# ViT block with a top-4 expert layer on one core: the two segments cut at other tiles, separately for the two expert stages, and half of f loaded from ScalarE's queue

## The chip, the core and the metric

One core of a Trainium2 chip runs the whole program in one launch. The metric is the device time of the execution in microseconds (us), as a median of several executions. A profile is one more execution, recorded by the hardware profiler; its span runs from the first to the last recorded instruction.

## The reference

128 images of 3x64x64 are cut into 16 patches each, embedded to D = 192, and a class token is put in front: 17 tokens per image, 2176 tokens in all. One attention block with a linear (elu+1) kernel follows, then an expert layer with two banks of 128 matrices, the feature side `f_know` and the residual side `r_know`. Only four experts per token count on either side.

```python
h = tok(x, W, b, pos);  h = concatenate([cls, h], axis=1)
h = h + attn(layernorm(h));  x2 = layernorm(h)
w_fk = topk4(softmax((x2 @ W_fk + b_fk) @ emb_fk_n.T))        # [token, 128], four are not zero
w_rk = topk4(softmax((x2 @ W_rk + b_rk) @ emb_rk_n.T))
hh  = sum_n w_fk[:, n] * (x2 @ f_know[n])      # f_know[n] is 192x128
out = h + sum_n w_rk[:, n] * (hh @ r_know[n])  # r_know[n] is 128x192
```

## The kernel before

All engines' programs are written out by hand in `vit_block`, with semaphores between them. The **front** (embedding, attention, logits, top 4) runs over NT = 19 tiles of 119 tokens (7 images). After it, everything goes by 17 tiles of 128 tokens.

The expert layer sorts by expert. For each tile, side q (0 feature, 1 residual) and k = 0..3, one indirect DMA of GpSimd writes the 128 token rows to slots in HBM (`scatter`), so that the slots of one expert lie together; after the matmuls another reads the results back (`gather`). The 17 tiles are split into two **segments** at `CUTS = (0, 9, 17)`, and each segment has slots of its own, so that one segment can be in the matmuls while GpSimd still serves the other. The four **stages** in order are FEAT[0], FEAT[1] (input `xs_d`, output `ys_d`, weights f) and REST[0], REST[1] (input `hs_d`, output `zs_d`, weights r).

A stage works in **chunks** of 512 slots, 2 units each. 8 chunks are *fixed*: block n of 32 slots belongs to expert n, and the weights stand in `W`. The others are *spare*: they take what overflows, the expert of a block is known only at run time, and its weights are first copied to a buffer. A spare chunk needs 4 **sets** of four matrices; sets go in pairs, one pair to a unit, and a pair is copied by VectorE (`beside`) or, every `share`-th one, by ScalarE (`weights`). FEAT[0] has 17 chunks, FEAT[1] 16, REST[0] 17, REST[1] 16. `ORDERS` alternates fixed and spare chunks as long as there are fixed ones.

What each engine does in a stage:
- SyncE, `experts`: loads the input of chunk c+3, stores the output of chunk c. It starts a stage when all scatters into it have landed (`x_sent`, `h_sent`). Behind FEAT[1] it loads h (1.6 MB) and the whole of r (12.6 MB).
- TensorE: `turn` transposes, `product` multiplies. ScalarE: `turned` and `product` move both results out of PSUM, and the ScalarE pairs of weights are copied between them in the same queue.
- VectorE: copies the other pairs. They are not free to run at any time: `beside(st, done, steps)` copies the share `done` of `steps` of a stage's pairs, and stands between the VectorE work on tiles, which itself waits for GpSimd's gathers. In `combine(t)` four gathered rows y become the row of h that is scattered for the residual side; in `finish(t)` four gathered rows z are added to the output.

The order of GpSimd's indirect DMAs, four of each kind per tile:
- x scatters of tiles 0 to 16, beginning in the last steps of the front;
- then, for t = 0 to 19, the scatter of h of tile t-3 (`spread_h`, waits for `combine(t-3)`) and the y gather of tile t. Ahead of the first tile of a segment stands a wait for everything that the feature stage of that segment stores (`all_stored`);
- then the z gathers of tiles 0 to 16, again with such a wait ahead of tiles 0 and 9.

G, the gathers' buffer, holds three tiles. The lower half of W gets the lower half of f in 16 small DMAs during the front. The upper half of W holds the front's small tensors, and the upper half of f is loaded there in two DMAs of 3 MB by SyncE when the front's last user is done (L405 to L409). `slots(t)` (VectorE, L871) works out the four slots of each token of a tile on both sides; `rank(t)` (TensorE) and `slack`, `SLK` give it ranks and the start of the spare blocks for each segment.

Of the kernel before, what the change touches and what calls it, by code (L numbers as in the profile page):

```python
# [16 lines left out]
NT = -(-B // IMGS)  # L17
# [8 lines left out]
CUTS = (0, 9, TILES)  # L26
NS = len(CUTS) - 1
TOKS = [(b - a) * TK for a, b in zip(CUTS, CUTS[1:])]
CHUNK = 4 * 128
FIXED = NN * BS // CHUNK  # L30
SPARES = [-(-((K * n - K) // BS * BS) // CHUNK) for n in TOKS]
CHUNKS = [FIXED + n for n in SPARES]
ROWS = [n * CHUNK for n in CHUNKS]
GROUPS = [n // 128 for n in ROWS]
ORDERS = [[c for p in zip(range(FIXED), range(FIXED, n)) for c in p] + list(range(n - FIXED, FIXED)) + list(range(2 * FIXED, n)) for n in CHUNKS]
ORDERS[0] = [0, 1] + [c for c in ORDERS[0] if c > 1]
NBLK = max(SPARES) * CHUNK // BS
# [3 lines left out]
MAXB = -(-max(TOKS) // BS)  # L41
# [39 lines left out]
def vit_block(nc, xt_d, wt_d, bias_d, wqkv_d, wproj_d, bproj_d, wmid_d, bmid_d, emb_d, f_d, r_d, const_d, out_d):  # L81
# [4 lines left out]
    with ctx:  # L86
# [10 lines left out]
        def dram(name, cols):  # L97
            return [nc.dram_tensor(f"{name}{s}", [ROWS[s], cols], f32, kind="Internal").ap() for s in range(NS)]

# [6 lines left out]
        xs_d, ys_d, zs_d = dram("xs", D), dram("ys", R), dram("zs", D)  # L106
        hs_d = [t.rearrange("r c -> (r c)")[0:n * R].rearrange("(r c) -> r c", c=R) for t, n in zip(xs_d, ROWS)]
# [14 lines left out]
        ZERO = GF[:, 0:max(ROWS) * D // 128 // ZPARTS]  # L122
        PAIR = GF[0:P, 0:2 * NT * K * K].rearrange("p (n k c) -> p n k c", n=2 * NT, k=K)
        GE = GF[:, 2 * NT * K * K:2 * NT * K * K + NS * NBLK].bitcast(bf16).rearrange("p (s n) -> p s n", s=2 * NS)
        SLK = GF[:, 1152:1152 + NS * 2 * NN].rearrange("p (s n) -> p s n", s=NS)
# [123 lines left out]
        class Stage:  # L249

            def __init__(self, n, src, dst):
# [3 lines left out]
                self.order = ORDERS[self.seg]  # L255
                self.chunks, self.units, self.sets = CHUNKS[self.seg], 2 * CHUNKS[self.seg], SPARES[self.seg] * 4
                before = [CHUNKS[i % NS] for i in range(n)]
# [7 lines left out]
                if self.rest:  # L265
                    homes = [W[:, NN * D:NN * 2 * R]]
                else:
                    homes = [ROOM[0:HC], X2[0:HC, 0:CUTS[1] if self.seg == 0 else TILES].rearrange("p t d -> p (t d)")]
# [58 lines left out]
        def seg(t):  # L327
            return sum(t >= c for c in CUTS[1:])

# [23 lines left out]
        def _(sp):  # L353
# [17 lines left out]
            def step(i, j):  # L371
# [18 lines left out]
                if not isinstance(i, int) or 0 <= t < TILES:  # L390
# [6 lines left out]
                    sp.dma_start(X2[:, ds(t, 1)].rearrange("p a d -> p (a d)"), x2_d[ds(t * TK, TK)]).then_inc(S[f"x2_in{seg(t) if isinstance(t, int) else 0}"], 16)  # L397
# [6 lines left out]

            sp.wait_ge(S["z_done"], NT)  # L405
# [407 lines left out]
        def _(dve):  # L813
# [209 lines left out]
            for t in range(EARLY + 2, CUTS[1]):  # L1023
                slots(t)
# [243 lines left out]
```

## Time and profile before

| | us |
|---|---|
| median of 3 runs (620.4 to 621.1) | 620.43 |
| the profiled execution | 619.43 |
| its span | 617.1 |

| engine | busy us | share of the span |
|---|---|---|
| TensorE, matmul | 418.4 | 68% |
| GpSimd | 361.1 | 59% |
| VectorE | 333.1 | 54% |
| ScalarE | 250.1 | 41% |

The profile's page gives busy shares over the whole span. They say little here, since the program is a row of stages with one limit each. What counts is who is waited for at the end of each stage. For this the timeline of one engine at a time (start, duration, engine, line, operation, output<-input, and in brackets the idle time before it with what ended it) and the chain of waits that ended last are of more use.

### The profile page before, as it was taken

To read this page: it belongs to the slowest core of one execution; us is meant where nothing else is said; L and a number is where in the kernel's file an instruction comes from. 1 tells how busy PE (TensorE), PEld (TensorE's weight loads), DVE (VectorE), ACT (ScalarE), POOL (GpSimd) and SP (SyncE) were. 2 spreads that over 40 slices of the span, in tenths; PEclk is the share of its full clock that TensorE was granted. 3 is DMA by queue.
4 is the path that set the end of the run, shared out by engine and by line. 5 is a ranking of instruction groups with operands and counts; after the bars stand their busy time and mean duration, and the time that the engine had idled before them with its cause. 6 is when DMAs were issued, how large, how long until landed. Compare 5 with 4: busy or idle time off the path is not lost.

```text
span 617.1 us, 16487 instructions
## 1 busy us (share of the span) xinstructions
PE 418.4 (68%) x5550; PEld 306.9 (50%) x5550; DVE 333.1 (54%) x1257; ACT 250.1 (41%) x743; POOL 361.1 (59%) x578
## 2 busy tenths in 40 slices
PE   2899999999999748369897789500277717773000
PEld 2778888888888523146665567300134403341000
DVE  2567788888888769828331844201532334671332
ACT  0434443544445210026773577400278825663000
POOL 1225354544545587777303777777777777761773
PEclk9999999999999755569997899955599968997555
DMA  7112557676774359978765678599778727894332
GB/s 222 48 37 72 168 164 256 203 256 195 252 218 119 114 144 224 253 246 249 212 214 175 180 241 243 165 416 419 270 244 269 252 103 247 277 301 157 92 96 57
DMA packets 60727, 124.56 MB, mean 202 GB/s; under 512 B 13351, under 2 KB 31317, under 8 KB 59957
## 3 DMA queue, kind: packets, MB, share of 16 engines
q1 hardware_dynamic: 46325, 88.43, 45.5%
q0 software_dynamic: 10880, 22.30, 11.9%
q10 hardware_dynamic: 3456, 12.98, 6.1%
q8 instruction: 37, 0.61, 0.4%
q14 instruction: 29, 0.24, 0.1%
HBM read 71.74 MB, written 51.94 MB: 200 GB/s over the span
## 4 chain that ended last, share of the span: by engine, by line
POOL 24%; PE 14%; issue 10%; DMA 7%; ACT 6%; DVE 3%; ACTq 1%; DVEq 0%; POOLq 0%; SPq 0%
POOL G L1161 12%; POOL xs L1157 11%; PE PB L655 9%; PE PB L633 4%; DMA zs<-ROOM 3%; ACT ROOM L344 2%; ACT XBT L769 1%; DMA G<-zs,IDX 1%; DMA xs<-X,IDX 1%; ACT H L777 1%; DMA ys<-H 1%; ACT ROOM L777 1%; DMA H<-xs 1%; ACTq L331 1%; DVE H L1120 1%
## 5 line engine op out<-in xcount | busy, mean ns | idle before, releaser
L655 PE MATMUL PB<-W,XBT 96*32 96x128 f32 (+1 forms) x2080 | 97.3, 318 | 30.1 <-ACT XBT L769 21.9
L1161 POOL DMA_INDIRECT G<-ys,IDX x68 | 66.4, 977 | 51.6 <-DMA ys<-H 31.5
L1161 POOL DMA_INDIRECT G<-zs,IDX x68 | 65.9, 969 | 35.1 <-issue 34.8
L655 PEld LDWEIGHTS PB<-W,XBT 96*32 96x32 f32 (+1 forms) x2080 | 55.4, 113 | 58.5 <-ACT XBT L769 32.1
L1157 POOL DMA_INDIRECT xs<-X,IDX x68 | 67.4, 991 | 21.5 <-issue 19.7
L1157 POOL DMA_INDIRECT xs<-HSTG,IDX x68 | 67.4, 991 | 20.7 <-issue 20.7
L769 ACT COPY XBT<-PB 96x512 f32<-96x512 f32 (+1 forms) x132 | 63.2, 479 | 32.5 <-PE PB L633 30.4
L633 PE MATMUL PB<-CST,ROOM 128*128 128x128 f32 x132 | 30.1, 315 | 58.9 <-issue 48.7
L1143 POOL TENSOR_TENSOR W<-W 119x1 f32<-119x1 f32 x38 | 8.5, 224 | 97.3 <-DVE W L946 81.7
L1120 DVE SCALAR_TENSOR_TENSOR H<-G,WT,H 128x192 f32<-128x192 f32 x68 | 28.4, 418 | 58.2 <-DMA G<-zs,IDX 56.4
L633 PE MATMUL PB<-CST,H 128*96 128x128 f32 x264 | 44.7, 296 | 20.5 <-DMA H<-xs 20.5
L344 DVE COPY ROOM<-W 96x256 f32 x140 | 32.9, 300 | 40.8 <-PE PB L655 33.5
L633 PEld LDWEIGHTS PB<-CST,ROOM 128*128 128x128 f32 x132 | 14.1, 148 | 79.7 <-issue 64.2
L1096 DVE TENSOR_SCALAR HSTG<-G,WT 128x128 f32<-128x128 f32 x17 | 5.1, 297 | 87.1 <-DMA G<-ys,IDX 87.1
L344 ACT COPY W<-W 128x192 f32 x112 | 31.0, 353 | 48.1 <-DMA W<-rknow 43.8
L513 PE MATMUL PB<-W 128*119 128x192 f32 x228 | 44.2, 348 | 7.1 <-DMA W<-xt 7.1
L633 PEld LDWEIGHTS PB<-CST,H 128*96 128x96 f32 x264 | 27.7, 133 | 34.1 <-issue 28.3
L777 ACT COPY ROOM<-PB 128x384 f32<-128x384 f32 x66 | 31.8, 481 | 31.4 <-PE PB L655 20.3
L513 PEld LDWEIGHTS PB<-W 128*119 128x119 f32 x228 | 39.9, 197 | 7.0 <-DMA W<-bias 7.0
L344 DVE COPY W<-W 128x192 f32 x160 | 33.1, 278 | 15.8 <-issue 7.9
L950 DVE TENSOR_TENSOR W<-PB,CST 119x476 f32<-119x476 f32 x57 | 36.6, 643 | 0.0
L777 ACT COPY H<-PB 128x256 f32<-128x256 f32 x66 | 24.5, 371 | 29.3 <-PE PB L655 28.3
(164 smaller groups left out, 884.5 us busy)
## 6 DMA issues: line engine op xcount, KB each, us to landing
H<-xs SPq DMA_DIRECT2D x33, 384.0 KB
zs<-ROOM SPq DMA_DIRECT2D x33, 384.0 KB
W<-rknow SPq DMA_DIRECT2D x4, 3072.0 KB, 25.6
ys<-H SPq DMA_DIRECT2D x33, 256.0 KB
ROOM<-xs SPq DMA_DIRECT2D x33, 256.0 KB
W<-xt SPq DMA_DIRECT2D x19, 357.0 KB, 4.2
xs<-G ACTq DMA_DIRECT2D x12, 544.0 KB, 3.8
W<-fknow SPq DMA_DIRECT2D x16, 384.0 KB, 6.0
```

The lines of the kernel that those rows point to most:

```text
L331: return nc.values_load_multi_w_load_instructions(ETAB[0:1, st.rest + 2 * st.seg, 4 * k:4 * k + 8], engines=[kind], min_val=0, max_val=(NN ...
L344: last = copy(st.WS[k % len(st.WS)][:, b * st.wcol:(b + 1) * st.wcol], W[0:st.m, ds(starts[b], st.wcol)])
L513: last = mm(PE_E, XT[:, j, k], WT[:, k], start=(k == 0), stop=(k == KC - 1))
L633: last = tr(PB[g % 2][0:st.m, t * 128:(t + 1) * 128], st.XB[:, c % NX, at:at + st.m], ID)
L655: last = mm(PB[2 + (n + 1) % 4][b * BS:(b + 1) * BS, g * st.n:(g + 1) * st.n], XBT[0:st.m, n % 2, col:col + BS], w[:, at:at + st.n], start ...
L769: nc.scalar.copy(XBT[0:st.m, n % 2, 0:width], PB[n % 2][0:st.m, 0:width]).then_inc(S["rows_T_evac"], 1)
L777: nc.scalar.copy(st.YB[:, g % 2, u % 2 * 2 * st.n:(u % 2 + 1) * 2 * st.n], PB[2 + (n + 1) % 4][:, 0:2 * st.n]).then_inc(S["mm_evac"], 1)
L950: V.tensor_tensor(SM[:, r].rearrange("p c e t -> p (c e) t"), PE_S[r].rearrange("p c e t -> p (c e) t"), IMASK.rearrange("p (o t) -> p o t ...
L1120: last = V.scalar_tensor_tensor(H[:, t], G[:, j, k], WT128[:, t, 1, k:k + 1], H[:, t], ALU.mult, ALU.add)
L1143: GP.tensor_tensor(c(0), MV[:, m, 1:2], LNC[:, 1:2], ALU.add).then_inc(S[s], 1)
L1157: pool.indirect_dma_start(out=dst, out_offset=bass.IndirectOffsetOnAxis(ap=IDX[:, t, q, k:k + 1], axis=0), in_=src, in_offset=None).then_i ...
L1161: pool.indirect_dma_start(out=G[:, t % 3, k, 0:cols], out_offset=None, in_=src, in_offset=bass.IndirectOffsetOnAxis(ap=IDX[:, t, q, k:k + ...
```

## The change

`CUTS` gets one border for each side: tile 6 on the feature side, tile 10 on the residual side. FEAT[0] then has 14 chunks (24 sets) where it had 17 (36 sets), FEAT[1] 19 (44 sets) for 16 (32), REST[0] 18 (40 sets) for 17 (36), REST[1] 15 (28 sets) for 16 (32): 33 and 33 as before. All tables by segment get a side index. In detail:
- FEAT[0] starts with four fixed chunks, the ones whose weights are in the lower half of f, and TensorE waits for the upper half only from unit 8 on (before: two fixed chunks, unit 4). ScalarE and VectorE still wait for it ahead of the stage.
- The two DMAs of the upper half of f are issued by ScalarE behind its front loop, with waits for `z_done`, `idx_kept`, `negmax`, `x2_ready` and all of `m_in`; they are gone from SyncE's queue.
- In `slots`, the last instruction becomes two (one for each side), and `slack1_kept` is waited for ahead of tile 6 and no longer ahead of tile 9.
- VectorE's share of FEAT[1] is spread over tiles 0 to 5 (before: 0 to 4) and stands in front of `combine(t)`, no longer behind it; the share of REST[0] begins at tile 10 (before: 9), that of REST[1] is spread over ten tiles (before: nine).
- GpSimd's waits for the stored stages stand at tile 6 on the feature side and tile 10 on the residual side. The rows that it accumulates for `rank` (`MPRE`) are reset for the halves separately.

```diff
-CUTS = (0, 9, TILES)
+CUTS = (0, 6, TILES), (0, 10, TILES)
...
-ORDERS[0] = [0, 1] + [c for c in ORDERS[0] if c > 1]
+HALF = FIXED // 2
+ORDERS[0][0] = list(range(HALF)) + [c for p in zip(range(FIXED, FIXED + HALF), range(HALF, FIXED)) for c in p] + list(range(FIXED + HALF, CHUNKS[0][0]))
...
-            sp.wait_ge(S["z_done"], NT)
-            sp.wait_ge(S["idx_kept"], NT)
-            sp.wait_ge(S["negmax"], NT)
-            for q in (2, 3):
-                sp.dma_start(W[0:HC, q * 8192:(q + 1) * 8192], f_d[:, q * 8192:(q + 1) * 8192]).then_inc(S["f_in_upper"], 16)
...
-                    if st is FEAT[0] and u == 4:
+                    if st is FEAT[0] and u == 2 * HALF:
                         pe.wait_ge(S["f_in_upper"], 32)
...
             act.wait_ge(S["zeroed"], 16 * ZPARTS * NS)
+            act.wait_ge(S["z_done"], NT)
+            act.wait_ge(S["idx_kept"], NT)
+            act.wait_ge(S["negmax"], NT)
+            act.wait_ge(S["x2_ready"], NT)
+            act.wait_ge(S["m_in"], 16 * TILES)
+            for q in (2, 3):
+                act.dma_start(W[0:HC, q * 8192:(q + 1) * 8192], f_d[:, q * 8192:(q + 1) * 8192]).then_inc(S["f_in_upper"], 16)
...
-                V.scalar_tensor_tensor(IDX[:, t], KLO[:, j], float(GROUPS[seg(t)]), KHI[:, j], ALU.mult, ALU.add).then_inc(S["idx_ready"], 1)
+                for q in range(2):
+                    last = V.scalar_tensor_tensor(IDX[:, t, q], KLO[:, j, q], float(GROUPS[q][seg(t, q)]), KHI[:, j, q], ALU.mult, ALU.add)
+                last.then_inc(S["idx_ready"], 1)
...
-            early, late = CUTS[1] - 4, CUTS[1]
+            early, late = CUTS[0][1], CUTS[1][1]
             dve.wait_ge(S["wq_back"], 16)
+            dve.wait_ge(x_sent[1], 16 * K * (TILES - CUTS[0][1]))
             for t in range(TILES):
-                combine(t)
-                if t == 0:
-                    dve.wait_ge(x_sent[1], 16 * K * (TILES - CUTS[1]))
                 if t < early:
                     beside(FEAT[1], t, early)
+                combine(t)
...
             for t in range(TILES):
-                if t < CUTS[1]:
-                    beside(REST[1], t, CUTS[1])
+                if t < late:
+                    beside(REST[1], t, late)
                 finish(t)
...
             for t in range(TILES + 3):
-                if t in CUTS[:-1]:
-                    FEAT[seg(t)].all_stored(pool)
+                if t in CUTS[0][:-1]:
+                    FEAT[seg(t, 0)].all_stored(pool)
                 if 3 <= t:
                     spread_h(t - 3)
                 if t < TILES:
-                    gather(t, 0, ys_d[seg(t)], R, S[f"y_in{t % 3}"])
+                    gather(t, 0, ys_d[seg(t, 0)], R, S[f"y_in{t % 3}"])
```

**GpSimd between the first y gathers and the second segment.** The rows are its instructions in order, with what they wait for; xs0 is also the memory of the first segment of h (`hs_d`), ys0 and ys1 are the results of FEAT[0] and FEAT[1]. Before, from the h scatter of tile 5 on:

```order
L1157 DMA xs0<-HSTG,IDX 8704x128 [waits h_ready]
L1157 DMA xs0<-HSTG,IDX 8704x128 x3
L1161 DMA G<-ys0,IDX 128x128 x4
L1157 DMA xs0<-HSTG,IDX 8704x128 [waits h_ready,stored1,stored0]
L1157 DMA xs0<-HSTG,IDX 8704x128 x3
L1161 DMA G<-ys1,IDX 128x128 x4
```

After, the same place, from the h scatter of tile 2 on:

```order
L1163 DMA xs0<-HSTG,IDX 9216x128 [waits h_ready]
L1163 DMA xs0<-HSTG,IDX 9216x128 x3
L1167 DMA G<-ys0,IDX 128x128 x4
L1163 DMA xs0<-HSTG,IDX 9216x128 [waits h_ready,stored1,stored0]
L1163 DMA xs0<-HSTG,IDX 9216x128 x3
L1167 DMA G<-ys1,IDX 128x128 x4
```

The wait for the results of FEAT[1] stood in front of the h scatter of tile 6, with 15 groups of four (nine gathers, six scatters) issued behind the wait for FEAT[0]; now it stands in front of that of tile 3, behind nine groups (six gathers, three scatters), and 25 groups come after it where 19 did.

**VectorE at the end of FEAT[0].** ROOM, X and X2 name the buffers of spare weights. Before, its last copy for FEAT[0], the first `combine`, and the first copy for FEAT[1]:

```order
L344 COPY ROOM<-W 96x256
L1096 TENSOR_SCALAR HSTG<-G,WT128 128x128 [waits y_in0,wq_back]
L1098 SCALAR_TENSOR_TENSOR HSTG<-G,WT128,HSTG 128x128 [waits comb1]
L1100 SCALAR_TENSOR_TENSOR HSTG<-G,WT128,HSTG 128x128 [waits comb2]
L1102 SCALAR_TENSOR_TENSOR HSTG<-G,WT128,HSTG 128x128 [waits comb3]
L331 TENSOR_LOAD ETAB [waits x_sent_segment1]
L344 ISA [waits mm_done]
L344 COPY ROOM<-W 96x256
```

After, the last copy for FEAT[0] and the first for FEAT[1]:

```order
L346 COPY ROOM<-W 96x256
L333 TENSOR_LOAD ETAB [waits x_sent_segment1,wq_back]
L346 ISA [waits mm_done]
L346 COPY ROOM<-W 96x256
L346 ISA
L346 COPY ROOM<-W 96x256
```

The copies for FEAT[1] have moved ahead of the `combine` that waits for the first y gather.

**ScalarE behind the front.** Before, the last two logits' exponentials and what follows:

```order
L687 ACTIVATE W,ZS<-W 119x128 [waits z_done,negmax]
L687 ACTIVATE W,ZS<-W 119x128
L753 COPY G<-PB 128x256 [waits slack1_done,zeroed]
L757 ACTIVATE ETAB<-PB 1x144 [waits etab_done]
L757 ACTIVATE ETAB<-PB 1x144 x3
```

After:

```order
L683 ACTIVATE W,ZS<-W 119x128 [waits z_done,negmax]
L683 ACTIVATE W,ZS<-W 119x128
L755 DMA W<-fknow 96x8192 [waits negmax,x2_ready,idx_kept,m_in,z_done,zeroed]
L755 DMA W<-fknow 96x8192
L757 COPY G<-PB 128x2x128 [waits slack1_done]
L761 ACTIVATE ETAB<-PB 1x176 [waits etab_done]
```

The two DMAs of f stand between ScalarE's last work of the front and its copy of the second segment's slack.

## Rows read from the trace of the kernel before

**Rows 1.** Timeline of GpSimd: start, duration, engine, line, operation, idle before

```profile
228.84 1.00 POOL L1157 DMA_INDIRECT xs<-X,IDX  x1 [0.17 <-issue]
...
242.91 0.97 POOL L1157 DMA_INDIRECT xs<-X,IDX  x1 [0.31 <-issue]
...
258.19 0.97 POOL L1157 DMA_INDIRECT xs<-X,IDX  x1 [0.30 <-issue]
...
332.10 0.98 POOL L1161 DMA_INDIRECT G<-ys,IDX  x1 [31.18 <-DMA ys<-H]
...
378.95 1.01 POOL L1157 DMA_INDIRECT xs<-HSTG,IDX  x1 [0.30 <-issue]
...
434.01 0.97 POOL L1157 DMA_INDIRECT xs<-HSTG,IDX  x1 [0.30 <-issue]
...
507.35 0.98 POOL L1161 DMA_INDIRECT G<-zs,IDX  x1 [0.30 <-issue]
...
567.59 0.94 POOL L1161 DMA_INDIRECT G<-zs,IDX  x1 [14.64 <-issue]
```

**Rows 2.** The two DMAs of the upper half of f, L409: issue and landing

```profile
L409 SPq DMA_DIRECT2D W<-fknow x2: 341/380/420, 228.1 to 228.5; - x2
...
DMA to landing us min/median/max: 17.3/24.1/31.0
```

**Rows 3.** The chain of waits, the last x scatter of segment 0: start, length

```profile
258.19 6.24 DMA xs<-X,IDX
```

**Rows 4.** Timeline of SyncE's queue; x4 is four DMAs, the last ending with the row

```profile
264.50 6.18 SPq L415 DMA_DIRECT2D H<-xs  x4
274.38 0.34 SPq L420 DMA_DIRECT2D ys<-H  x1
...
277.55 0.33 SPq L420 DMA_DIRECT2D ys<-H  x1
...
329.24 0.33 SPq L420 DMA_DIRECT2D ys<-H  x1
...
339.19 0.34 SPq L420 DMA_DIRECT2D ys<-H  x1
...
347.14 0.34 SPq L420 DMA_DIRECT2D ys<-H  x1
...
385.24 10.10 SPq L420 DMA_DIRECT2D ys<-H  x4
...
440.34 4.37 SPq L415 DMA_DIRECT2D ROOM<-xs  x4
447.90 0.33 SPq L420 DMA_DIRECT2D zs<-ROOM  x1
...
485.24 0.33 SPq L420 DMA_DIRECT2D zs<-ROOM  x1
...
508.37 4.50 SPq L415 DMA_DIRECT2D ROOM<-xs  x4
...
552.91 11.62 SPq L420 DMA_DIRECT2D zs<-ROOM  x4
```

**Rows 5.** Timeline of VectorE: the last slots; the last copies of REST[1]

```profile
259.89 0.17 DVE L890 SCALAR_TENSOR_TENSOR IDX<-KLO,KHI 128x8 int32<-128x8 int32 x1
...
555.13 1.44 DVE L344 COPY W<-W 128x192 f32 x8 [0.97 <-issue]
557.05 1.78 DVE L1120 SCALAR_TENSOR_TENSOR H<-G,WT,H 128x192 f32<-128x192 f32 x4 [0.48 <-DMA G<-zs,IDX]
```

**Rows 6.** Timeline of ScalarE: its first copy of FEAT[0]

```profile
269.57 0.58 ACT L769 COPY XBT<-PB 96x512 f32<-96x512 f32 x1 [8.92 <-PE PB L633]
```

**Rows 7.** Busy time by stretch while r is loaded; columns of the first line

```profile
core 0: us, PE busy (x) PEld busy (x) DVE busy (x) ACT busy (x) POOL busy (x), PEclk, DMA share, GB/s
...
406.00:438.00 32.00, 0.00 (x0) 0.00 (x0) 3.36 (x10) 0.00 (x0) 24.38 (x26) 0.50 1.00 416
```

## What is predicted, and from what

> **What bounds the kernel now.** I first followed GpSimd's timeline, since its indirect DMAs join all the stages. It scatters x up to about 301, then has nothing to do for 31.18 us: its first y gather, at 332.10, waits for what FEAT[0] stores [rows 1]. From there to the first z gather at 507.35 it issues 136 DMAs without a gap, 175.25 us or 1.29 us each, the only idle time before each being 0.30 us of issue. The reader should see that nobody makes GpSimd wait in this stretch, and that REST[1] waits for its end: SyncE loads the first chunk at 508.37, 1.0 us after the last h scatter [rows 1, 4]. Then 14.64 us of idle time until REST[1] is stored (567.59), and eight tiles of z gathers with the last `finish` behind them, 617.1 - 567.6 = 49.5 us, to the end.
>
> So the end is a sum of four waits: x scattered; FEAT[0] stored; GpSimd's 34 groups of four; REST[1] stored. Next I read SyncE's queue for the pace of the matmul stages [rows 4]. FEAT[1] stores its last chunk at 385.24 + 10.10 - 0.33 = 395.0 and is readable some 2.9 us later (as 329.24 to 332.10 for FEAT[0]), at 397.9. GpSimd gets to that wait, in front of the h scatter of tile 6, only after 60 DMAs, at about 332.1 + 60 x 1.29 = 409.5. **That wait has 11.6 us of slack now; this is the number that the change spends.**
>
> **The start of FEAT[0].** It waits for 36 x scatters. The 36th is issued at 258.19 and has landed at 264.43, 6.24 us later [rows 1, 3]. That delay comes from the upper half of f: issued at 228.1 and 228.5, the later one lands 31.0 us on, at 259.5 [rows 2], and scatters share the DMA engines with it. Twelve scatters were issued ahead of 228.84 [rows 1]. If hardly any of the next 24 lands beside f, they come in the 4.9 us after 259.5, 0.2 us each; with 12 fewer to wait for (24 in all, the last issued at 242.91), FEAT[0] starts 2.5 us earlier, at 262.0. The bounds are 0 and 8.2: ScalarE also waits for the last `slots`, which ends at 260.06 [rows 5] and now 1.3 us later with 13 further instructions of 0.1 us, so its first copy, at 269.57 now [rows 6], can't come before 261.4. I take 2.5 because the 6.24 us say that f holds the scatters back.
>
> Moving f to ScalarE's queue I cost at nothing: the condition that came last for SyncE holds for ScalarE too, ScalarE is otherwise waiting for `slack1_done`, and the same bytes go over the same engines. The Trainium skill (Trainium Kernel Development and Optimization, Key Constraints) says that DMAs from SyncE's, ScalarE's and GpSimd's queues run on the same 16 DMA engines and that issuing from several saves only the issue time. By that rule this part of the change buys 0; it speaks against it, and the 31 us to landing agree.
>
> **FEAT[0], 14 chunks for 17.** First store 9.88 us after the load (264.50 to 274.38). An undisturbed chunk takes 3.17 us (274.38 to 277.55). The 16 steps to 329.24 took 54.86 us, 4.1 more than 16 x 3.17: four pairs of weights are copied by ScalarE, between its other work, 1.03 us each [rows 4]. Now 13 steps, three such pairs, and the last pair is copied just before it is used, because two spare chunks follow each other: +0.9. 262.0 + 9.9 + 41.2 + 3.1 + 0.9 = **317.1**, against 329.24, and the first y gather at 317.1 + 2.9 = **320.0**, 12.1 us earlier.
>
> **FEAT[1], 19 chunks for 16.** First store 9.95 us after FEAT[0]'s last (329.24 to 339.19). The second came 7.95 us later, at 347.14, since VectorE copied for it only behind `combine(0)`. With `beside` in front this becomes 3.17: a gain of 4.8. The remaining 14 steps took 47.9 us, 3.5 above 14 x 3.17, 0.87 for each of four ScalarE pairs. Now 18 steps, seven pairs, and two of them just before use among the four spare chunks at the end: 317.1 + 9.95 + 57.1 + 6.1 + 1.8 = **392.1**, readable at **395.0**. Both feature stages together have 33 chunks as before, so this is only 2.9 us earlier than the 397.9 of now. VectorE's part of a step can now hold up `combine(t)` until a buffer comes free, but only the first three h scatters need it before 395.
>
> **GpSimd.** From 320.0 it issues six gathers and three scatters per k, 36 DMAs or 46.4 us, and is done at 366.4. Then it waits for FEAT[1] until 395.0: 28.6 us of new idle time. Behind it stand 14 h scatter groups and 11 y gather groups, 100 DMAs, which took 378.95 to 507.35 = 128.4 us. They end at **523.4**; now they end at 507.35. This is the main term: +16.0.
>
> **REST[0], 18 chunks for 17.** It needs the h scatters of tiles 0 to 9, the 52nd DMA after the wait: 395.0 + 66.8 + 1.0 = 462.8 (now 440.34). First store 7.56 us later, then 3.11 us per chunk ((485.24 - 447.90)/12), 17 steps, and two spare chunks in a row at the end, 1.0 each more: 462.8 + 7.6 + 52.9 + 2.0 = 525.3. REST[0] now ends with GpSimd, where before it was done well ahead (its last chunks even waited for GpSimd). The first z gather waits for it: 525.3 + 2.9 = **528.2**, against 507.35: +20.9.
>
> **REST[1], 15 chunks for 16.** By its own pace it would be 3 us shorter. But VectorE's last two pairs (for chunk 13) stand behind `finish(8)`. That `finish` started 557.05 - 507.35 = 49.7 us after the first z gather, VectorE having been busy with a copy (555.13) just before [rows 5]; I take 49.0. Then 1.8 for the `finish`, 4.0 for two pairs (1.44 to 1.8 us each and the reading of the table between), three units of matmul 3.9: last store at 528.2 + 58.7, and the z gather of the second segment 3.4 us behind it (564.2 to 567.59) [rows 1, 4]: 528.2 + 62.1 = 590.3. Before, the same distance was 60.2.
>
> **The end.** Seven tiles of z gathers for eight: 49.5 - 5.1 = 44.4. 590.3 + 44.4 = 634.7, against a span of 617.1: +17.6. The profiled execution itself had 619.43, so 637.0 for its like; the median is 1.0 above it: **638.0 us**.
>
> Small edits are hidden: one more VectorE instruction per tile in `slots` (GpSimd needs 5.1 us per tile, `slots` about 2.2); halves of `MPRE` reset on GpSimd, which waits for VectorE in the front; four fixed chunks first and unit 8 for the upper half of f, which has landed (259.5) before the first chunk is in.
>
> **Rivals.**
> 1. *Only GpSimd's order counts* (0.17): ScalarE's copies cost REST[0] less than I take, and it is stored when the last h scatter is out. The first z gather comes at 523.4 to 524: 4.5 us less, 633.5. For it: 3.11 us a chunk holds two waits that need not recur.
> 2. *The scatters get past f* (0.10): the first copy of FEAT[0] comes at 261.4, all of it 5.7 us earlier, 632.3. Against it stand the 6.24 us. The Trainium skill (DMA: Bandwidth & Descriptors, Queues, rings and completion order) says that each DMA engine goes round its queues packet by packet. Read as a fair share for the scatters, that would give this rival's 632.3.
> 3. *r starves the gathers* (0.08): SyncE loads r right behind FEAT[1], with the DMA engines 1.00 busy for 32 us [rows 7]. Until now GpSimd entered this with 60 DMAs done and tiles in hand; now tile 6's scatter and gather are the first to go into it. If a gather takes over 20 us to land, GpSimd waits in front of the h scatters of tiles 6 and 7: 5 to 8 us, 645.
> 4. *Faster* (0.05): FEAT[1] is readable by 381 or earlier. That decides the sign: 381 + 128.4 + 1 + 62.1 + 44.4 = 617. It takes rival 2's start (-5.7) and also feature stages with none of ScalarE's stalls (-3.1 - 6.1 - 2.7): 377.4, a span of 613.3, 616.6 in the median. Nothing in the rows speaks for such a pace: no stretch of four chunks had it.
> 5. *It doesn't do what it says*: FEAT[1]'s early start is lost because VectorE waits for `wq_back` in front of it. That was read back by SyncE's tenth chunk, before FEAT[0]'s end; 0.02, +4.
>
> **Chances.** Forecast 0.58, the rivals 0.17, 0.10, 0.08, 0.05, 0.02. The range must hold forecast and rivals 1 and 2 together, down to 628, and most of rival 3: 628 to 645. This measurement can tell about 0.2% from no change: slower by more 0.93, within 0.02, faster 0.05.
>
> **What would show it.** The first y gather at 320, then an idle time of some 28 us on GpSimd in front of an h scatter, released by a DMA ys<-H at 395; no gap after it for 100 DMAs; REST[1]'s first load at about 525 rather than 508; TensorE waiting for VectorE's copies in REST[1] until `finish(8)`; 28 z gathers at the end, beginning at 590. I am wrong if GpSimd's new idle time is under 15 us, or if the last gather group begins before 573.

## The result and the profile after

The changed kernel takes **636.7 us** (median of 4 runs, 635.0 to 637.7); the kernel before took 620.4 on the same chip. The ratio is 1.0248, 95% interval 1.0217 to 1.028: slower by 16.3 us. The forecast was 638.0, in a range of 628 to 645. The profiled execution has a span of 635.5 us (before 617.1).

The timeline of GpSimd after the change, which answers to [rows 1] (start, duration, engine, line, operation, idle time before and what ended it):

```profile
228.97 1.00 POOL L1163 DMA_INDIRECT xs<-X,IDX  x1 [0.17 <-issue]
...
243.07 0.97 POOL L1163 DMA_INDIRECT xs<-X,IDX  x1 [0.30 <-issue]
...
321.35 0.98 POOL L1167 DMA_INDIRECT G<-ys,IDX  x1 [20.19 <-DMA ys<-H]
...
396.30 1.01 POOL L1163 DMA_INDIRECT xs<-HSTG,IDX  x1 [28.62 <-DMA ys<-H]
...
522.88 0.97 POOL L1163 DMA_INDIRECT xs<-HSTG,IDX  x1 [0.30 <-issue]
528.60 0.97 POOL L1167 DMA_INDIRECT G<-zs,IDX  x1 [4.74 <-DMA zs<-ROOM]
...
591.02 0.95 POOL L1167 DMA_INDIRECT G<-zs,IDX  x1 [12.03 <-issue]
```

Most of the account stands in these rows. The first y gather comes 10.8 us earlier (321.35, was 332.10). But after 36 DMAs GpSimd has nothing to do for 28.62 us, where before the only idle time ahead of a DMA was the 0.30 us of issue, and the z gathers of the second segment begin at 591.02, which was 567.59. The sum, against the rows of before: -10.8 (start), +28.3 (new wait, 28.62 for 0.30), +4.4 (wait for REST[0], 4.74 for 0.30), -0.8 (the same 136 DMAs, a bit closer together), +2.2 for REST[1] (62.4 for 60.2), -5.0 (one tile fewer behind it) = +18.3; the span grew by 18.4.

SyncE's queue, as in [rows 4]:

```profile
261.92 7.49 SPq L411 DMA_DIRECT2D H<-xs  x4
273.48 0.34 SPq L416 DMA_DIRECT2D ys<-H  x1
...
310.30 8.22 SPq L416 DMA_DIRECT2D ys<-H  x3
...
328.46 0.34 SPq L416 DMA_DIRECT2D ys<-H  x1
...
332.59 0.33 SPq L416 DMA_DIRECT2D ys<-H  x1
...
380.93 13.14 SPq L416 DMA_DIRECT2D ys<-H  x4
...
463.68 4.25 SPq L411 DMA_DIRECT2D ROOM<-xs  x4
471.25 0.34 SPq L416 DMA_DIRECT2D zs<-ROOM  x1
...
514.28 11.76 SPq L416 DMA_DIRECT2D zs<-ROOM  x4
526.20 4.77 SPq L411 DMA_DIRECT2D ROOM<-xs  x4
```

FEAT[0] stores its last chunk at 310.30 + 8.22 - 0.34 = 318.2, FEAT[1] at 393.7, REST[0] at 525.7. The second store of FEAT[1] follows the first by 4.1 us where it took 7.95.

The two DMAs of f, now issued by ScalarE (L755), as in [rows 2]:

```profile
L755 ACTq DMA_DIRECT2D W<-fknow x2: 376/412/449, 228.3 to 228.7; - x2
...
DMA to landing us min/median/max: 18.0/24.6/31.1
```

ScalarE's first copy of FEAT[0], as in [rows 6], and VectorE's last copies for REST[1] with the `finish` in front of them, as in [rows 5]:

```profile
268.29 0.58 ACT L773 COPY XBT<-PB 96x512 f32<-96x512 f32 x1 [6.81 <-PE PB L629]
```

```profile
578.03 1.78 DVE L1126 SCALAR_TENSOR_TENSOR H<-G,WT,H 128x192 f32<-128x192 f32 x4 [3.62 <-DMA G<-zs,IDX]
580.37 1.44 DVE L346 COPY W<-W 128x192 f32 x8 [0.55 <-issue]
582.44 1.44 DVE L346 COPY W<-W 128x192 f32 x8 [0.63 <-PE PB L651]
```

The first of these rows is `finish(8)`, the ninth of its kind after the first z gather; the last two pairs are copied behind it.

While r is loaded, the DMA engines are as full as before [rows 7], and TensorE rests at 1.2 GHz (granted clock 0.50):

```profile
406.00:438.00 32.00, 0.00 (x0) 0.00 (x0) 2.76 (x8) 0.10 (x1) 24.38 (x26) 0.50 1.00 415
```

### The profile page after: what moved, and what is told of

Read it like the earlier page. It is cut to its first block, busy times and chain, and to the rows that moved or that the text cites. A ratio compares the mean times of both kernels' runs of the same rounds, so it can differ in the third digit from the quotient of the medians.

```text
span 635.5 us, 16509 instructions
## 1 busy us (share of the span) xinstructions
PE 420.4 (66%) x5550; PEld 305.7 (48%) x5550; DVE 332.0 (52%) x1266; ACT 253.8 (40%) x751; POOL 360.2 (57%) x580
## 4 chain that ended last, share of the span: by engine, by line
PE 16%; DMA 15%; POOL 12%; issue 12%; ACT 8%; DVE 2%; ACTq 1%; SPq 1%; POOLq 0%; DVEq 0%
PE PB L651 11%; POOL G L1167 9%; DMA W<-rknow 6%; PE PB L629 5%; DMA xs<-X,IDX 3%; DMA zs<-ROOM 3%; POOL xs L1163 2%; ACT W L346 2%; ACT ROOM L346 2%; ACT XBT L773 2%; DMA H<-xs 1%; ACT H L781 1%; DMA G<-zs,IDX 1%; DMA ys<-H 1%; ACT ROOM L781 1%
## 5 line engine op out<-in xcount | busy, mean ns | idle before, releaser
L651 PE MATMUL PB<-W,XBT 96*32 96x128 f32 (+1 forms) x2080 | 100.6, 323 | 32.1 <-ACT XBT L773 18.3
L1163 POOL DMA_INDIRECT xs<-HSTG,IDX x68 | 67.4, 992 | 49.0 <-DMA ys<-H 28.6
L773 ACT COPY XBT<-PB 96x512 f32<-96x512 f32 (+1 forms) x132 | 63.2, 479 | 50.2 <-PE PB L629 48.2
L1126 DVE SCALAR_TENSOR_TENSOR H<-G,WT,H 128x192 f32<-128x192 f32 x68 | 28.6, 420 | 54.3 <-DMA G<-zs,IDX 52.5
L629 PE MATMUL PB<-CST,H 128*96 128x128 f32 x264 | 44.3, 295 | 18.9 <-DMA H<-xs 18.9
L346 DVE COPY ROOM<-W 96x256 f32 x132 | 30.4, 294 | 50.0 <-PE PB L651 44.8
```

The costliest lines, as they stand in the source:

```text
L346: last = copy(st.WS[k % len(st.WS)][:, b * st.wcol:(b + 1) * st.wcol], W[0:st.m, ds(starts[b], st.wcol)])
L629: last = tr(PB[g % 2][0:st.m, t * 128:(t + 1) * 128], st.XB[:, c % NX, at:at + st.m], ID)
L651: last = mm(PB[2 + (n + 1) % 4][b * BS:(b + 1) * BS, g * st.n:(g + 1) * st.n], XBT[0:st.m, n % 2, col:col + BS], w[:, at:at + st.n], start ...
L773: nc.scalar.copy(XBT[0:st.m, n % 2, 0:width], PB[n % 2][0:st.m, 0:width]).then_inc(S["rows_T_evac"], 1)
L1126: last = V.scalar_tensor_tensor(H[:, t], G[:, j, k], WT128[:, t, 1, k:k + 1], H[:, t], ALU.mult, ALU.add)
L1163: pool.indirect_dma_start(out=dst, out_offset=bass.IndirectOffsetOnAxis(ap=IDX[:, t, q, k:k + 1], axis=0), in_=src, in_offset=None).then_i ...
```

## The experiments

Twelve kernels ran in three sets; all kernels of a set share their runs of the kernel before (its medians: 621.3, 621.3 and 620.1). Ratios are to those; a ratio is the better measure, since single runs differ by more than 0.5%.

| kernel | median us | ratio, 95% interval | span us |
|---|---|---|---|
| the change (first measurement) | 636.7 | 1.0248 (1.0217 to 1.0280) | 635.5 |
| f back in SyncE's queue | 637.3 | 1.0269 (1.0216 to 1.0322) | 631.3 |
| feature border 9 | 625.5 | 1.0059 (1.0025 to 1.0094) | 623.3 |
| feature border 9, copies over 5 tiles | 621.8 | 1.0016 (0.9988 to 1.0044) | 618.6 |
| residual border 9 | 637.9 | 1.0256 (1.0205 to 1.0306) | 637.0 |
| three h scatters ahead of the wait | 623.1 | 1.0029 (0.9995 to 1.0062) | 620.1 |
| copies for REST[1] over 7 tiles | 627.6 | 1.0103 (1.0026 to 1.0179) | 624.2 |
| without the upper half of f | 637.7 | 1.0260 (1.0206 to 1.0313) | 634.6 |
| the same, stand-in copy later | 630.7 | 1.0169 (1.0136 to 1.0203) | 627.6 |
| before, REST[1]'s copies over 7 tiles | 618.6 | 0.9973 (0.9952 to 0.9995) | 616.9 |
| before, FEAT[1]'s copies in front | 621.1 | 1.0028 (0.9996 to 1.0060) | 616.5 |
| combination, borders 7 and 10 | **606.3** | 0.9737 (0.9683 to 0.9792) | 607.9 |
| combination, borders 8 and 10 | 610.5 | 0.9830 (0.9800 to 0.9861) | 608.5 |

**1. f back in SyncE's queue.**

```diff
+            sp.wait_ge(S["z_done"], NT)
...
+            for q in (2, 3):
+                sp.dma_start(W[0:HC, q * 8192:(q + 1) * 8192], f_d[:, q * 8192:(q + 1) * 8192]).then_inc(S["f_in_upper"], 16)
...
-            for q in (2, 3):
-                act.dma_start(W[0:HC, q * 8192:(q + 1) * 8192], f_d[:, q * 8192:(q + 1) * 8192]).then_inc(S["f_in_upper"], 16)
```

> The changed kernel (636.7) with the two DMAs of the upper half of f back in SyncE's queue, all else as changed. My theory: the queue costs and gains nothing, since the DMA engines are the same; f lands 31 us behind its issue again, FEAT[0] is loaded at 262.0, and the time is 636.7, within 1 us. Rival (the queue matters: ScalarE's queue takes more or less of the DMA engines from the x scatters than SyncE's does): FEAT[0]'s load and everything behind it shift by 2 us or more, 634 or 639.

1.0269 against 1.0248, well inside each other's intervals. Landing took a median of 24.2 us from SyncE's queue and 24.6 from ScalarE's, and FEAT[0] was loaded at 261.25 against 261.92. The traced execution of this kernel has a shorter span, 631.3 against 635.5, with the first y gather 1.6 us earlier and the h scatters behind the wait 2.8 us earlier; it was the fastest of its four (633.5), and the medians do not follow it. The queue is worth nothing that can be measured.

**2. The feature border back at 9.**

```diff
-CUTS = (0, 6, TILES), (0, 10, TILES)
+CUTS = (0, 9, TILES), (0, 10, TILES)
```

> The changed kernel with the border of the feature side back at tile 9 (FEAT[0] 17 chunks, FEAT[1] 16), the residual border left at 10. My theory: the 28.6 us that GpSimd waits for FEAT[1] are gone, since it has 60 DMAs to issue before that wait; it issues 136 DMAs from about 332 without a gap, REST[0] is loaded at about 446, its last chunk is stored at about 509, the first z gather comes at 508 to 512, and the end is 62 + 44.4 us later: a span of 615 to 619, 616 to 620 in the median. Rival (the other parts, the border of the residual side and the new order of copies, carry the loss): the time stays above 630.

The new wait is gone, and with it most of the loss, but 625.5 was over 5 us above what I expected. The edit did a second thing: `early` is the feature border, so VectorE's copies for FEAT[1] were now spread over nine tiles, and each share stands behind a `combine` that waits for gathers. FEAT[1] was stored only at 406.6, and SyncE loads r behind it:

```profile
406.64 0.33 SPq L416 DMA_DIRECT2D ys<-H  x1
409.42 4.12 SPq L440 DMA_DIRECT2D W<-rknow  x4
...
451.61 0.82 SPq L411 DMA_DIRECT2D ROOM<-xs  x2
```

GpSimd went through without a gap, so the slack read before the change was real; yet FEAT[1] was done some 12 us later than in the kernel before (395.0), r was loaded later by as much, and REST[0] was loaded at 451.61 instead of 446. So the run was repeated with that part undone too:

```diff
-            early, late = CUTS[0][1], CUTS[1][1]
+            early, late = 5, CUTS[1][1]
```

> The run with the feature border back at 9, and VectorE's copies for FEAT[1] also spread over tiles 0 to 4 again, as before the change (with the border alone they were spread over nine tiles, FEAT[1] was stored at 407 and r behind it kept the DMA engines busy to 448). My theory: FEAT[1] is stored by 392 to 396, r is in by 434, REST[0] is loaded with the last h scatter of tile 9 at 446, the first z gather comes 65 us later at 511 (as 463.7 to 528.6 in the changed kernel), z gathers of the second segment at 573 and a span of 617 to 618.5: 618 to 620.5. So the residual border and the new orders are worth nothing, within 2 us. Rival (REST[0] with 18 chunks and the late start of REST[1] at the low clock cost of themselves): 624 to 626 as with the border alone.

1.0016 (0.9988 to 1.0044): with the feature border and its copies as before, nothing is left of the loss. REST[0] was loaded at 448.18 (2 us later than I expected), the z gathers came at 511.79 and 574.29, and 621.8 is 1.3 us above the range that I had given. The other parts of the change, the residual border, the order of chunks, the queue and `beside` in front, are together worth 0.16%, which can't be told from nothing.

**3. The residual border back at 9.**

```diff
-CUTS = (0, 6, TILES), (0, 10, TILES)
+CUTS = (0, 6, TILES), (0, 9, TILES)
```

> The changed kernel with the border of the residual side back at tile 9, the feature border left at 6. My theory: GpSimd waits for FEAT[1] as now (28.6 us, to 396), the last h scatter is out at 524, and the first z gather comes with it at 524 to 525 rather than 528.6, because REST[0] has one chunk less and starts four DMAs earlier; then 60 us of REST[1] and 49.5 us for eight tiles: a span of 633 to 635, 634 to 636 in the median. Rival (the residual border costs as much as the feature border): under 628.

No change (1.0256). The first z gather came with the last h scatter, at 524.37, as expected, 4.2 us earlier; but REST[1] then took 63.0 us, not 60, and the tail is a tile longer: a span of 637.0 where I expected 633 to 635, and a median of 637.9 where I expected 634 to 636. Ahead of REST[1] TensorE had done nothing at all from 519 to 527, and it began at a granted clock of 0.50, 1.2 GHz; before it had still done 1.35 us of matmul from 500 to 508. Whether that makes the 3 us is not shown. VectorE's copies do not: in this REST[1], with nine tiles for them as before, TensorE never waited for one.

**4. Three h scatters ahead of the wait.** This is the test of the mechanism: the border stays at 6, only the order of GpSimd's DMAs around the new wait changes.

```diff
+                late = CUTS[0][1] <= t < CUTS[0][1] + 3
+                if t == CUTS[0][1]:
+                    for s in range(t - 3, t):
+                        spread_h(s)
                 if t in CUTS[0][:-1]:
                     FEAT[seg(t, 0)].all_stored(pool)
-                if 3 <= t:
+                if 3 <= t and not late:
                     spread_h(t - 3)
```

> The changed kernel with the h scatters of tiles 3, 4 and 5 (12 DMAs) moved ahead of GpSimd's wait for FEAT[1], so that they are issued in its idle time; behind the wait the y gathers of tiles 6, 7 and 8 follow each other. My theory: 88 DMAs are left behind the wait instead of 100, at 1.29 us: REST[0] is loaded 12 to 15 us earlier, at 449 to 452, its last chunk is stored at about 513, the first z gather comes at 513 to 516 and the span is 620 to 623, the median 621 to 625. Rival A (the loss hangs on when FEAT[1] is done, not on what GpSimd has left to issue): 636, no change. Rival B (the gathers that now go first meet the load of r and land late, so that VectorE and with it the scatters of h stall): 5 to 8 us less gain, 628 to 631.

623.1, as expected: 12 DMAs moved gave back 13.6 us, rival A (636) was off by 13 us. GpSimd's timeline around the wait:

```profile
366.33 1.00 POOL L1167 DMA_INDIRECT G<-ys,IDX  x1 [0.30 <-issue]
368.55 1.01 POOL L1163 DMA_INDIRECT xs<-HSTG,IDX  x1 [1.22 <-DVE HSTG L1109]
...
377.07 0.97 POOL L1163 DMA_INDIRECT xs<-HSTG,IDX  x1 [3.59 <-DVE HSTG L1109]
...
390.33 0.97 POOL L1163 DMA_INDIRECT xs<-HSTG,IDX  x1 [8.42 <-DVE HSTG L1109]
...
396.80 0.97 POOL L1167 DMA_INDIRECT G<-ys,IDX  x1 [1.67 <-DMA ys<-H]
...
512.74 0.97 POOL L1167 DMA_INDIRECT G<-zs,IDX  x1 [4.07 <-DMA zs<-ROOM]
```

FEAT[1] is ready at the same time (396.80 for 396.30), so at one and the same end of FEAT[1] the time falls by what GpSimd no longer has to issue behind it. (The end of FEAT[1] counts just as well: experiment 6 moves it.) The first z gather came 15.9 us earlier, 12 x 1.29 = 15.5.

**5. Copies for REST[1] over 7 tiles.**

```diff
-                if t < late:
-                    beside(REST[1], t, late)
+                if t < 7:
+                    beside(REST[1], t, 7)
```

> The changed kernel with VectorE's copies for REST[1] shared over the first 7 tiles of the last loop instead of 10; nothing else is changed. My theory: TensorE waits in REST[1] for copies that stand behind finish(8), which waits for z gathers; the last four waits between stores (7.6, 3.8, 5.4 and 3.6 us) shrink to about 3.2 each and REST[1]'s last store comes 6 to 8 us earlier: z gathers of the second segment at 583 to 585 instead of 591.0, 629 to 631 in the median. Rival (TensorE at 1.2 GHz or ScalarE's own pairs set REST[1]'s pace): 3 us or less, 634 to 637.

627.6, 9.1 us less in the median, with an interval of 0.8% to either side, and 11.3 us less in the span, where I expected 6 to 8: the mechanism was right, its size underrated. TensorE's waits in REST[1], by line (line waited at, what for, us in total, times, longest), after the change, then with this edit:

```profile
PE PB L651 <- DVE W L346: 11.4, 7, 2.9
PE PB L629 <- DMA ROOM<-xs: 4.4, 1, 4.4
PE PB L651 <- ACT XBT L773: 2.7, 4, 1.0
```

```profile
PE PB L651 <- ACT XBT L773: 7.2, 9, 1.4
PE PB L629 <- DMA ROOM<-xs: 4.1, 1, 4.1
```

All 11.4 us of waiting for VectorE's copies are gone. The waits for ScalarE (`turned`) grew by 4.5 us, so together they fell by 7.2 us, while the stretch between the two z gathers fell by 11.0 (from 62.4 to 51.4). TensorE's clock has a part in the rest: from 534 to 542 the granted clock was 0.92, where it was 0.73 after the change. GpSimd goes from its 40 gathers of the first segment straight on (0.72 us of idle time at 579.51, was 12.03), so it is now GpSimd that sets this stretch. The same edit on the kernel before:

```diff
-                if t < CUTS[1]:
-                    beside(REST[1], t, CUTS[1])
+                if t < 7:
+                    beside(REST[1], t, 7)
```

> The kernel before with VectorE's copies for REST[1] over the first 7 tiles of the last loop instead of 9, nothing else. My theory: REST[1] is held by its copies here too; from the first z gather (507) to the first of the second segment it takes 53 to 55 us instead of 60.2, a span of 611 to 613: 5 to 7 us less than before. Rival (with nine tiles the copies came in time): no change.

A miss: 1.6 us faster (0.9973), not 5 to 7. In the kernel before TensorE hardly waited for copies in REST[1]:

```profile
PE PB L633 <- DMA ROOM<-xs: 10.2, 2, 9.0
PE PB L655 <- ACT XBT L769: 8.6, 11, 1.7
PE PB L655 <- DVE W L344: 1.1, 3, 0.6
```

1.1 us was all there was to take. That wait is made by the change, with its residual border at 10 and the copies over ten tiles: the two runs with the feature border at 9 and the same REST[1] have it too (11.1 us, and 6.8 us with the copies of FEAT[1] over five tiles), the run with the residual border at 9 has none.

**6. The start of FEAT[0] without f.**

```diff
-                act.dma_start(W[0:HC, q * 8192:(q + 1) * 8192], f_d[:, q * 8192:(q + 1) * 8192]).then_inc(S["f_in_upper"], 16)
+                nc.scalar.copy(W[0:HC, q * 8192:(q + 1) * 8192], W[0:HC, (q - 2) * 8192:(q - 1) * 8192]).then_inc(S["f_in_upper"], 16)
```

> The changed kernel with the upper half of f not loaded: in its place ScalarE copies the lower half over it, in its idle time, so that 6.3 MB less go over the DMA engines; the experts of the upper half are multiplied with wrong weights, the instructions are the same. My theory (f holds the x scatters back, and the last slots hold the rest): the 24 scatters that FEAT[0] waits for have landed long before VectorE's last slots (260.9), its input is loaded some 15 us earlier, its first copy on ScalarE comes at 261.5 to 263.5 instead of 268.3, and the whole is 5 to 7 us shorter: 630 to 632. Rival (the scatters lag for another reason, as their own descriptors): FEAT[0] is loaded at 262 again, 636.7.

The first half of the theory held: FEAT[0]'s input was loaded at 244.87. But the run was no faster, since the copy held up something else, ScalarE's short copy of the slack for `slots` behind it:

```profile
227.79 13.94 ACT L756 COPY W<-W 96x8192 f32<-96x8192 f32 x2 [5.23 <-DMA ROOM<-m]
241.64 0.36 ACT L758 COPY G<-PB 128x256 f32<-128x256 f32 x1
...
266.09 1.05 ACT L774 COPY XBT<-PB 96x512 f32<-96x512 f32 x2
```

That short copy stood at 234.92 in the changed kernel; `slots` ended 4.7 us later, and TensorE ran the first two chunks at the low clock: from 268 to 276 the granted clock was 0.56, where it was 0.75 in the changed kernel. So the stand-in was moved behind ScalarE's short copies (in the code, behind the increment of `etab_ready`):

> As the run without the upper half of f, but ScalarE's copy that stands in for it comes behind its two short copies for slots, which it held up by 6.7 us there, so that slots ended at 265.4. The experts of the upper half are again multiplied with wrong weights. My theory: slots end at 260.9 again, FEAT[0]'s input is there long before, the first copy comes at 261.5 to 263 instead of 268.3, the first two chunks take 4.8 us each at TensorE's lower clock, and what is left is 4 to 5 us all the way to the end: a span of 630 to 632, 631 to 633. Rival (the start of FEAT[0] is not on the path): 636 to 637.

630.7 (1.0169): the first store at 267.89, 5.6 us earlier than the 273.48 of the changed kernel, and all of it was still there at the first y gather (315.74 for 321.35) and at the next segment's h scatters (390.84 for 396.30). FEAT[0]'s start lies on the path, and f beside the scatters costs 5 to 6 us. An earlier load of f could save no more than that with `slots` as they are, since the last `slots` (261.7) then come last.

**7. FEAT[1]'s copies in front, on the kernel before.**

```diff
             for t in range(TILES):
-                combine(t)
                 if t == 0:
                     dve.wait_ge(x_sent[1], 16 * K * (TILES - CUTS[1]))
                 if t < early:
                     beside(FEAT[1], t, early)
+                combine(t)
```

> The kernel before with VectorE's copies for FEAT[1] in front of combine instead of behind it, nothing else: the part of the change that lets FEAT[1] start early. My theory: the second store of FEAT[1] comes 3.2 to 4.2 us behind the first instead of 7.95, FEAT[1] is stored some 4 us earlier, and nothing further on moves, since GpSimd reaches its wait for FEAT[1] only 11.6 us after that: no change within 1 us. Rival (FEAT[1]'s end matters through r, which is loaded behind it): 3 to 4 us faster.

No change (1.0028, 0.9996 to 1.0060). The second store followed the first by 4.2 us (341.70, 345.94), but the first came 1.3 us later than before, and FEAT[1] ended 63.2 us behind FEAT[0], which had been 65.8: 2.6 us less, and none of it reached the end, as GpSimd gets to that wait later. The slack of 11.6 us holds from this side too.

**8. The combination.** Feature border 7, residual border 10, the h scatters of tiles 4 to 6 ahead of the wait, REST[1]'s copies over 7 tiles:

```diff
-CUTS = (0, 6, TILES), (0, 10, TILES)
+CUTS = (0, 7, TILES), (0, 10, TILES)
...
-                if t < late:
-                    beside(REST[1], t, late)
+                if t < 7:
+                    beside(REST[1], t, 7)
...
+                late = CUTS[0][1] <= t < CUTS[0][1] + 3
+                if t == CUTS[0][1]:
+                    for s in range(t - 3, t):
+                        spread_h(s)
...
-                if 3 <= t:
+                if 3 <= t and not late:
                     spread_h(t - 3)
```

> All that the study showed to pay, together: feature border at 7, residual border at 10, the h scatters of tiles 4, 5 and 6 ahead of GpSimd's wait for FEAT[1], and the copies for REST[1] over 7 tiles. My theory: first y gather at 325, FEAT[1] readable at 397, 80 DMAs behind it: REST[0] loaded at 438 to 441 (r is in by 434), first z gather at 503 to 505, second segment's z gathers at 558 to 561, span 602 to 606, median 604 to 609. Rival (the y gathers of tiles 7 to 9 go into the load of r and land late, and the copies keep VectorE from combine): REST[0] at 445 or later, 612 or more. Rival (GpSimd's order is no longer what counts once REST[0] starts at 440): REST[0] and REST[1] take 130 us between them whatever the order, 611 to 614.

606.3 (0.9737, 0.9683 to 0.9792): 2.6% faster than the kernel before and 30 us faster than the change as made. GpSimd's timeline:

```profile
325.70 1.22 POOL L1167 DMA_INDIRECT G<-ys,IDX  x1 [22.77 <-DMA ys<-H]
...
394.63 0.97 POOL L1163 DMA_INDIRECT xs<-HSTG,IDX  x1 [0.31 <-DMA ys<-H]
...
507.11 0.97 POOL L1167 DMA_INDIRECT G<-zs,IDX  x1 [6.97 <-DMA zs<-ROOM]
...
563.49 0.95 POOL L1167 DMA_INDIRECT G<-zs,IDX  x1 [5.79 <-issue]
```

Between the first y gather and REST[0] GpSimd never waits, and it starts 6.4 us earlier than in the kernel before. But it then waits 6.97 us for REST[0], which has 18 chunks now, and the first z gather comes at 507.11, where it came at 507.35: the head start goes into the longer REST[0]. What this trace gains on the kernel before, 9.2 us of span, lies behind that: 3.9 us in REST[1] (56.4 for 60.2) and 5.1 us for one tile less at the end (44.4 for 49.5). Against the second run of experiment 2 (borders 9 and 10), the first z gather is 4.7 us earlier and REST[1] 6.1 us shorter. The traced execution was the slowest of the four (609.7); where the others are faster, no trace shows. No run has borders 9 and 10 together with seven tiles for REST[1]'s copies, so what the feature border itself adds is read from these rows and not shown by a run. One step more, the feature border at 8:

> The fastest run so far (606.3: feature border 7, residual border 10, three h scatters ahead of the wait, REST[1]'s copies over 7 tiles) with the feature border at 8: FEAT[0] two sets of four weights and a chunk longer. My theory: GpSimd was not waiting for FEAT[1] any more at 7, so a later border only delays the first y gather (325.7) by 3 to 4 us, and with it everything up to the first z gather: 608 to 611. Rival (REST[0]'s own pace sets its end, since GpSimd waited 6.97 us there): GpSimd's 3 to 4 us are swallowed, 605 to 607.

610.5, as expected. The first y gather came at 330.85 and the first z gather at 511.79, some 5 us later than with the border at 7, where I expected 3 to 4. The two traced spans are only 0.6 us apart (608.5 and 607.9), as REST[1] took 52.3 us for 56.4 in these executions; the medians are 4.2 us apart. Here the y gathers behind the wait went into the load of r, and for the first time in the study that reached GpSimd (VectorE's first `combine` behind the wait, then GpSimd):

```profile
429.38 0.29 DVE L1103 TENSOR_SCALAR HSTG<-G,WT 128x128 f32<-128x128 f32 x1 [28.58 <-DMA G<-ys,IDX]
```

```profile
431.10 1.01 POOL L1163 DMA_INDIRECT xs<-HSTG,IDX  x1 [2.96 <-DVE HSTG L1109]
```

## Why the prediction held, point by point

| step | predicted | measured |
|---|---|---|
| FEAT[0] loaded / first store | 262.0 / 271.9 | 261.9 / 273.5 |
| FEAT[0] last store | 317.1 | 318.2 |
| FEAT[1] last store / readable | 392.1 / 395.0 | 393.7 / 396.3 |
| idle time before the h scatter of tile 3 | 28.6 | 28.62 |
| the 100 DMAs behind it | 128.4 | 127.9 |
| REST[0] loaded / last store | 462.8 / 525.3 | 463.7 / 525.7 |
| first z gather | 528.2 | 528.6 |
| from there to the second segment's | 62.1 | 62.4 |
| from there to the end | 44.4 | 44.5 |
| median | 638.0 | 636.7 |

**The main term** (+28.6 of idle time with 100 DMAs behind it) was right in size and is shown as the cause twice: undoing the border takes the loss away, and moving 12 DMAs to the other side of the wait gives 15.9 us back in the trace.

**FEAT[0]'s start** was right for its load; the first store came 1.6 us later than forecast, so the term "9.88 us to the first store" was mis-sized: it measured 11.6, and 10.2 to 11.5 in the traces of experiments 1, 3, 4 and 5, which have the same FEAT[0]. The four loads took 7.49 us where they took 6.18. That they shared the engines with scatters that were catching up is likely, with a busy share of 1.03 from 260 to 268, but no run tests it. Every later time up to 396 carries this 1 to 1.6 us; half a microsecond of it was lost again in the 100 DMAs, which ran at 1.28 us each rather than 1.29.

**f holds the scatters back**: right. The 24th scatter was issued at 243.07 and the load followed at 261.92; without f it was issued at 244.60 and the load followed at 247.02. FEAT[0] was loaded 18.9 us after the issue of the 24th scatter with f beside it, 2.4 us without, and the first copy came at 268.3, not 261.4. The DMA queues of the changed kernel (packets, MB, share of the engines; q10 carries f, q0 GpSimd's DMAs) show it directly, from 228 to 244 and then in the 2.6 us after f has landed, 259.4 to 262:

```profile
q10 hardware_dynamic: 105, 3.21, 89.0%
q0 software_dynamic: 100, 0.24, 6.2%
```

```profile
q0 software_dynamic: 499, 1.02, 106.8%
```

The Trainium skill (DMA: Bandwidth & Descriptors, Queues, rings and completion order) has each DMA engine go round its queues packet by packet, from which rival 2 took a fair share for the scatters. The trace agrees with the rule and not with the share: for 105 packets of f there were 100 of the scatters in these 16 us (from 244 to 259.4, 119 and 245), but a packet of f held some 31 KB and one of theirs 2.4 KB. In all 31 us beside f the scatters moved 0.75 MB, and 1.02 MB in the 2.6 us behind it.

**The queue at nothing**: right, by experiment 1. The Trainium skill (Trainium Kernel Development and Optimization, Key Constraints) says that issuing from several queues saves issue time only, and the run agrees, with 24.2 and 24.6 us to landing.

**REST[1] behind `finish(8)`**: right for the changed kernel in mechanism and size (it began at 578.03, 49.4 us after the first z gather, forecast 49.0, and the last store came at 586.8, forecast 586.9), and spreading the copies differently removed it. TensorE's seven waits for copies lie all over the stage, though, and not only at its end. But the expectations that I built on it afterwards missed twice: I took the 60.2 us of the kernel before to have the same cause (it was worth 1.1 us there), and with seven tiles I expected 6 to 8 us of gain where 11.3 were to be had.

**Rival 1** (528.6, not 524) did not come about: REST[0] ended 1.8 us behind the last h scatter (522.88 + 0.97, 525.7), and its results had then to be readable. **Rival 3** did not either: the gathers of tile 6 were issued from 401.45 to 405.2, and `combine(6)` began at 415.36, 10 us after the last of them, at the end of 26.60 us in which VectorE had nothing to do. But GpSimd had 24 DMAs to issue behind the wait before it needed that row of h, at 427, and never waited. With the border at 8 and three h scatters ahead, the same thing cost it 3 us. **Rival 4** needed FEAT[1] readable by 381; even without f it was 390.8. **Rival 5** was absent (4.1 us between FEAT[1]'s first two stores).

The forecast median is 1.3 us too high although the forecast span (634.7) was 0.8 us too low: the last step put the median 1.0 us above the profiled execution, as it was before, and here the profiled execution was the longest of the four and the median 1.0 us below it. That these two errors work against each other is luck.

## What to carry to other kernels

When a stage is made shorter so that a serving engine can start sooner, look at what that engine does when it runs out: the time it gains at the front is worth nothing if it stops again at the next wait with the same queue behind it. Count the instructions ahead of each wait against the time at which the wait is over, put the border where both meet, and move what does not need the wait to its other side; here that, with REST[1]'s copies over seven tiles, turned +2.5% into -2.6%. And a share of side work that is spread over n steps of another loop has to be counted again whenever n, or the loop's pace, changes.

## What the hardware showed that I had not expected

- Small indirect DMAs beside a large load can get as many packets as it does and still few bytes (100 for 105, and 0.24 MB for 3.21, in the first 16 us of f). The 24 x scatters beside 6.3 MB of f were all in only 18.9 us after the last was issued, against 2.4 us without f. The y gathers of a tile beside r were in 10 to 12 us after the last of them was issued (tile 6 after the change, tile 8 with the border at 8).
- A wait for data can cost TensorE clock as well. Early in REST[1] of the changed kernel TensorE waited 2.62 us for a copy. Sixteen matmuls took 0.88 us ahead of that wait and 1.51 us behind it, and 0.86 us again from 542.34 on:

```profile
534.79 0.88 PE L651 MATMUL PB<-W,XBT 128*32 128x192 f32 x16
...
538.66 1.51 PE L651 MATMUL PB<-W,XBT 128*32 128x192 f32 x16 [2.62 <-DVE W L346]
...
542.34 0.86 PE L651 MATMUL PB<-W,XBT 128*32 128x192 f32 x16
```

The granted clock (0.50 is 1.2 GHz, 1.00 is 2.4 GHz) was 0.50 from 526 to 534 and 0.73 from 534 to 542. With the copies over seven tiles that wait is gone, and after the same 0.50 the clock was 0.92. Busy time by stretch (PE busy, PEld, DVE, ACT, POOL, clock, DMA share, GB/s), after the change, then with the copies over seven tiles:

```profile
526.00:534.00 8.00, 4.43 (x38) 2.19 (x38) 0.74 (x5) 1.60 (x4) 4.19 (x5) 0.50 0.72 220
534.00:542.00 8.00, 5.38 (x59) 2.32 (x55) 4.55 (x16) 4.56 (x14) 6.17 (x7) 0.73 0.57 165
```

```profile
526.00:534.00 8.00, 5.17 (x40) 2.49 (x40) 1.68 (x10) 2.02 (x5) 4.69 (x5) 0.50 0.73 231
534.00:542.00 8.00, 6.28 (x90) 3.19 (x90) 5.11 (x17) 5.45 (x18) 6.04 (x7) 0.92 0.73 228
```

- Runs of one kernel on one core differed by up to 1% from the median in these sets, more than the 0.2% that the first runs suggested. With intervals of 0.2 to 0.8% to either side, a difference of 2 us between two of these kernels can't be told from none.
